# Sums by source: adding scatters of merged lanes into DRAM tables, in place of records that are scattered and read back

## The edit

A tile's 128 edges with the same source are merged first: the sources of the tile are laid along the free axis by TensorE (key_rows), compared with the sources along the partitions (same_source), and the matrix of equal pairs multiplies the hidden vectors (combine), so that each of the equal lanes holds the sum. A last column of powers of two tells the first of the equal lanes; it gets the source's row as its target, all others a spare row of their own (place). One indirect transfer per tile then adds the 128 rows to a table in DRAM. An adding scatter waits for the one before it in the same table. There is one table of 65-word rows for the edges, and four tables of 32-word rows for the neighbours, one for each tile of a round. The records, the count of edges by source ahead of the edges, the stage that sums the records, the second schedule, and the neighbours' gathers are gone. In the neighbours' stage a tile's messages come from the resident node rows by a matmul (the product of both one-hot matrices), and are scattered with the targets kept from the edge stage. The tables are set to zero early and loaded once at the end of their stage.

```diff
+TABLES = 1
+ZW = 8 * ACC
...
+            sp.wait_ge(relu_ready, NI * R)
+            for k in range(TABLES):
+                sp.wait_ge(sct[k], 16 * (U // TABLES) * NI * R)
+            half = NBP // 2
+            for m in range(2):
+                for k in range(TABLES):
+                    sp.dma_start(acc_in[k][:, m * half:(m + 1) * half, :], acc_t[k].rearrange("(p b) c -> p b c", p=P)[:, m * half:(m + 1) * half, :]).then_inc(ld_acc[m], 16)
+            for u in range(U):
+                sp.wait_ge(sct1[u], 16 * NI * R)
+                sp.dma_start(out_in[u], out_t[u].rearrange("(p b) c -> p b c", p=P)).then_inc(ld_out[u], 16)
...
-            def scatter_records(i, r):
-                pool.wait_ge(pos_ready, i * R + r + 1)
-                pool.sem_inc(pool_tick, 1)
-                pool.wait_ge(relu_ready, i * R + r + 1)
-                pool.sem_inc(pool_tick, 1)
-                for u in range(U):
-                    nc.gpsimd.indirect_dma_start(
-                        out=records, out_offset=bass.IndirectOffsetOnAxis(ap=pos[:, r, u:u + 1].bitcast(U32), axis=0),
-                        in_=rec[:, r, u, :], in_offset=None, bounds_check=end, oob_is_err=False).then_inc(sct[r], 16)
...
+            def add_sums(i, r, u, very_first):
+                v = i * R + r + 1
+                if u == 0:
+                    pool.wait_ge(pos_ready, v)
+                    pool.sem_inc(pool_tick, 1)
+                    pool.wait_ge(send_ready, v)
+                    pool.sem_inc(pool_tick, 1)
+                if not (very_first and u < TABLES):
+                    pool.wait_ge(sct[u % TABLES], 16 * ((v - 1) * (U // TABLES) + u // TABLES))
+                    pool.sem_inc(pool_tick, 1)
+                nc.gpsimd.indirect_dma_start(
+                    out=acc_t[u % TABLES], out_offset=bass.IndirectOffsetOnAxis(ap=pos[:, r, u:u + 1].bitcast(U32), axis=0),
+                    in_=send[:, r, u, 0:ACC], in_offset=None, bounds_check=end, compute_op=ALU.add).then_inc(sct[u % TABLES], 16)
...
+                        for u in range(U):
+                            if m2 < gathers:
+                                gather_t2(s + m2 // 8, m2 % 8, r2, u)
+                            add_sums(s * 8 + m, r, u, first and m == 0 and r == 0)
...
+            def add_messages(i, first, last):
+                for r in range(R):
+                    v = i * R + r + 1
+                    pool.wait_ge(msg_ready, v)
                     pool.sem_inc(pool_tick, 1)
-                    nc.gpsimd.tensor_copy(src_row[:, w, :], pairs[:, bass.ds((i * SW + w) * W, W), 0]).then_inc(src_row_copied, 1)
-                    pool.wait_ge(src_row_copied, i * SW + w + 1)
-                    pool.sem_inc(pool_tick, 1)
-                    for r in range(R):
-                        if not (first and w == 0):
-                            pool.wait_ge(ssum_ready, (i * SW + w) * R + r + 1 - R)
+                    for u in range(U):
+                        if not (first and r == 0):
+                            pool.wait_ge(sct1[u], 16 * (v - 1))
                             pool.sem_inc(pool_tick, 1)
-                        for u in POOL_HOT:
-                            ins = nc.gpsimd.tensor_scalar(s_oh[r][:, u, :], iota128[:, :], src_row[:, w, r * U + u:r * U + u + 1], None, ALU.is_equal)
-                        ins.then_inc(phot_ready, 1)
-            rounds_of(pool, NI // SW, src_one_hots)
-            pool.wait_ge(h2_written, 16)
-            behind = (W - 1 + NB) // W + 1
-            assert behind + 2 <= RING and RING % SW == 0 and RING & (RING - 1) == 0
-            def gather_h2(i, first, windows=RING):
-                for w in range(windows):
-                    k = w % SW
-                    pool.wait_ge(ld_didx[k], 16 * (i * (RING // SW) + w // SW + 1))
-                    pool.sem_inc(pool_tick, 1)
-                    if not first:
-                        pool.wait_ge(nsum_ready, R * (i * RING + w - RING + behind))
-                        pool.sem_inc(pool_tick, 1)
-                    for t in range(W):
                         nc.gpsimd.indirect_dma_start(
-                            out=h2g[:, w * W + t, :], out_offset=None, in_=h2_rows,
-                            in_offset=bass.IndirectOffsetOnAxis(ap=didx[:, k, t, 1:2].bitcast(U32), axis=0)).then_inc(gh[k], 16)
-            gather_h2(0, True)
-            with pool.Fori(1, TW // RING) as i:
-                gather_h2(i, False)
-            gather_h2(TW // RING, False, TW % RING)
+                            out=out_t[u], out_offset=bass.IndirectOffsetOnAxis(ap=pos[:, r, u:u + 1].bitcast(U32), axis=0),
+                            in_=send[:, r, u, 0:D], in_offset=None, bounds_check=end, compute_op=ALU.add).then_inc(sct1[u], 16)
+            rounds(pool, add_messages)
...
+            def combined(i, r, first):
+                v = i * R + r + 1
+                act.wait_ge(comb_ps, v)
+                act.sem_inc(act_tick, 1)
+                if not first:
+                    for k in range(TABLES):
+                        act.wait_ge(sct[k], 16 * (U // TABLES) * (v - R))
+                        act.sem_inc(act_tick, 1)
+                    act.wait_ge(pos_ready, v - R)
+                    act.sem_inc(act_tick, 1)
+                nc.scalar.activation(send[:, r, :, :].rearrange("p u c -> p (u c)"), pb[5 + r % 2][:, 0:U * REC], ACT.Copy).then_inc(send_ready, 1)
...
+            def messages(i, first, last):
+                for r in range(R):
+                    v = i * R + r + 1
+                    act.wait_ge(cm_ps, v)
+                    act.sem_inc(act_tick, 1)
+                    if not (first and r < 2):
+                        act.wait_ge(msg_ps, v - 2)
+                        act.sem_inc(act_tick, 1)
+                    nc.scalar.activation(ohd[:, r % 2, :, :].rearrange("p u n -> p (u n)"), pb[0][:, :], ACT.Copy).then_inc(cms_ready, 1)
+                    for u in range(U):
+                        if not first:
+                            act.wait_ge(sct1[u], 16 * (v - R))
+                            act.sem_inc(act_tick, 1)
+                    nc.scalar.copy(pos[:, r, :], idx_all[:, bass.ds(i * W + r * U, U)])
+                    act.wait_ge(msg_ps, v)
+                    act.sem_inc(act_tick, 1)
+                    nc.scalar.activation(send[:, r, :, 0:D], pb[5 + r % 2][:, 0:U * D].rearrange("p (u f) -> p u f", u=U), ACT.Copy).then_inc(msg_ready, 1)
+            rounds(act, messages)
...
+            def key_rows(i, r, done, free=None):
+                v = i * R + r + 1
+                pe.wait_ge(key_ready, v)
+                pe.sem_inc(pe_tick, 1)
+                if free is not None:
+                    pe.wait_ge(free, v - 1)
+                    pe.sem_inc(pe_tick, 1)
+                for u in range(U):
+                    j = bass.ds(i * W + r * U + u, 1)
+                    row = pb[4][:, u * P:(u + 1) * P]
+                    nc.tensor.matmul(row, dig_all[:, j, 0].broadcast_to([P, P]), ident128_h[:, :], start=True, stop=False)
+                    ins = nc.tensor.matmul(row, dig_all[:, j, 1].broadcast_to([P, P]), ident_h[:, :], start=False, stop=True)
+                ins.then_inc(done, 1)
...
+            def combine(i, r, first):
+                v = i * R + r + 1
+                pe.wait_ge(alike_ready, v)
+                pe.sem_inc(pe_tick, 1)
+                if not (first and r < 2):
+                    pe.wait_ge(send_ready, v - 2)
+                    pe.sem_inc(pe_tick, 1)
+                for u in range(U):
+                    ins = nc.tensor.matmul(pb[5 + r % 2][:, u * REC:(u + 1) * REC], alike[:, r % 2, u, :], rec[:, r, u, :], start=True, stop=True)
+                ins.then_inc(comb_ps, 1)
...
+                    ahead = (i, r + 1) if r < R - 1 else None if last else (i + 1, 0)
                     hidden(i, r, gathered)
-                    if r < R - 1:
-                        transposes(i, r + 1)
-                    elif not last:
-                        transposes(i + 1, 0)
-                    counts(i, r, first)
-                    if r < R - 1:
-                        expand(i, r + 1)
-                    elif not last:
-                        expand(i + 1, 0)
+                    if ahead:
+                        transposes(*ahead)
+                        key_rows(*ahead, keyrow_ps, alike_ready)
+                        expand(*ahead)
                     sums(i, r, first)
+                    combine(i, r, first)
...
+            def message_counts(i, r, first):
+                v = i * R + r + 1
+                pe.wait_ge(alike1_ready, v)
+                pe.sem_inc(pe_tick, 1)
+                if not (first and r == 0):
+                    pe.wait_ge(cms_ready, v - 1)
+                    pe.sem_inc(pe_tick, 1)
+                for u in range(U):
+                    ins = nc.tensor.matmul(pb[0][:, u * P:(u + 1) * P], ohd_h[:, r % 2, u, :], alike_h[:, r % 2, u, :], start=True, stop=True)
```

(237 more changed lines are left out.)

452 lines of the change are left out of this document (121 added, 331 removed).

## The computation

```python
src, dst = edge_index                       # dst is sorted, src is not
h = relu(layernorm(x))
fwd = concat(h[dst], h[src], edge_attr)     # 200000 x 80
bwd = concat(h[src], h[dst], edge_attr)
m = relu(concat(fwd, bwd) @ Wf1 + bf1) @ Wf2 + bf2
flow = segment_sum(m, concat(dst, src))     # 12500 x 64
x = x + relu(flow @ Wn1 + bn1) @ Wn2 + bn2
h = relu(layernorm(x))
return x + segment_sum(h[dst], src)         # neighbours
```

## The kernel as it stood

| what | before |
|---|---|
| time, median of 3 runs (lowest to highest) | 9170.66 us (9152.46 to 9171.0) |
| the profiled execution | 9159.88 us, span 9158.2 us |
| busy: PE, PEld, DVE, ACT, POOL | 4619.0, 4201.4, 3218.2, 1377.3, 5200.5 us |
| mean granted clock of TensorE | 0.583 of full speed |

### One profiled run, no edit

The page is one execution under the profiler, slowest core; times in us unless marked ns, Lnnn a source line. Parts: engine busy times, 40 slices in busy tenths (PEclk is TensorE's granted clock), DMA queues, the critical chain, the costliest instruction groups (busy, mean ns, idle before and its releaser), DMA issues. The chain is left out here.

```text
span 9158.2 us, 126454 instructions
## 1 busy us (share of the span) xinstructions
PE 4619.0 (50%) x23195; PEld 4201.4 (46%) x23196; DVE 3218.2 (35%) x15355; ACT 1377.3 (15%) x4288; POOL 5200.5 (57%) x5767
## 2 busy tenths in 40 slices
PE   3555445455555555555555556899940333333335
PEld 3444444444444444444444445799830322333325
DVE  4333333333333333333333334566620322222224
ACT  2111111111111111111111112344310000000000
POOL 2555555555555555555555554566637566666663
PEclk7656666666666666666666666555555555555555
DMA  4111111111111111111111111233211111111111
GB/s 125 32 35 31 32 31 32 31 32 31 32 32 31 31 31 32 32 31 32 31 31 31 31 32 23 53 72 72 60 15 12 10 12 12 12 12 12 12 12 13
DMA packets 1109383, 290.37 MB, mean 32 GB/s; under 512 B 992782, under 2 KB 1058701, under 8 KB 1108518
## 3 DMA queue, kind: packets, MB, share of 16 engines
q1 hardware_dynamic: 954950, 91.76, 8.2%
q0 software_dynamic: 153824, 183.68, 8.1%
q10 hardware_dynamic: 384, 12.94, 0.4%
HBM read 223.49 MB, written 82.32 MB: 33 GB/s over the span
## 5 line engine op out<-in xcount | busy, mean ns | idle before, releaser
L620 POOL DMA_INDIRECT records<-rec,pos x1664 | 1645.1, 989 | 2017.4 <-DVE pos L1251 1474.9
L674 POOL DMA_INDIRECT ring<-h_rows,didx x1568 | 1496.7, 955 | 927.3 <-issue 483.0
L610 POOL DMA_INDIRECT ring<-t_rows,sidx x1568 | 1530.9, 976 | 483.2 <-issue 478.4
L921 PE MATMUL bank<-ring,ident 128*128 x3328 | 1097.3, 433 | 874.2 <-ACT cmb L744 684.8
L1236 DVE TENSOR_TENSOR acc<-acc,bank 128x65 f32 x3328 | 734.2, 221 | 1818.5 <-remote 1097.6
L921 PEld LDWEIGHTS bank<-ring,ident 128*128 128x128 f32 x3328 | 885.4, 325 | 914.3 <-issue 904.8
L922 PE MATMUL bank<-w,cmb 113*128 113x128 f32 x3328 | 1023.3, 410 | 0.0
L1245 DVE TENSOR_TENSOR prod<-bank,q_row 128x392 f32<-128x392 f32 x416 | 235.7, 567 | 2062.7 <-remote 1842.1
L904 PE MATMUL bank<-oht,h 128*96 128x128 bf16 x1664 | 286.2, 304 | 1251.6 <-ACT oht L738 818.8
L1236 DVE TENSOR_TENSOR xs<-xs,bank 128x32 f32 x1664 | 304.6, 183 | 1699.8 <-remote 1232.4
L922 PEld LDWEIGHTS bank<-w,cmb 113*128 113x128 f32 x3328 | 886.7, 325 | 0.0
(11 more groups left out here) (209 smaller groups left out, 7111.1 us busy)
## 6 DMA issues: line engine op xcount, KB each, us to landing
ring<-records SPq DMA_DIRECT2D x104, 536.0 KB, 4.2
rec_i<-by_d_sd SPq DMA_DIRECT2D x1664, 1.0 KB
cmb<-by_d_ea SPq DMA_DIRECT2D x1664, 8.0 KB
records<-rec,pos POOLq DMA_INDIRECT x1664
ring<-t_rows,sidx POOLq DMA_INDIRECT x1568
ring<-h_rows,didx POOLq DMA_INDIRECT x1568
by_d_ea<-in_ea ACTq DMA_DIRECT2D x8, 1579.0 KB, 25.2
t_rows<-cmb SPq DMA_DIRECT2D x26, 256.0 KB, 2.2
```

Source lines behind the costliest of these rows:

```text
L610: nc.gpsimd.indirect_dma_start(out=ring[:, m * W + r * U + u, :], out_offset=None, in_=t2_rows, in_offset=bass.IndirectOffsetOnAxis(ap=sid ...
L620: nc.gpsimd.indirect_dma_start(out=records, out_offset=bass.IndirectOffsetOnAxis(ap=pos[:, r, u:u + 1].bitcast(U32), axis=0), in_=rec[:, r ...
L674: nc.gpsimd.indirect_dma_start(out=h2g[:, w * W + t, :], out_offset=None, in_=h2_rows, in_offset=bass.IndirectOffsetOnAxis(ap=didx[:, k, t ...
L921: nc.tensor.matmul(p, ident[:, :], ring[:, bass.ds(at[u], 1), :].rearrange("p a c -> p (a c)"), start=True, stop=False)
```

## Expected

The prediction took one-table adding scatters, each waiting for the last landing, to bound the edges: 190 us before them, 5870 edges, 170 table and nodes, 2410 neighbours, 60 final additions and store, 8700 us in sum; range 8200 to 9600.

## Measured

Change in run time: +11.2%.

The changed kernel takes 10198.99 us (median of 8 runs, 10175.67 to 10203.63), against 9168.47 us before (median of 8 runs, 9142.51 to 9181.26): ratio 1.1123, 95% interval 1.1107 to 1.1139. It is slower by 11%, outside the range on record and on the other side of the forecast.

The account below looks back on a forecast made before the run.

Parts of the forecast that it names:

- The records' pass falls away, some 800 us.: After the edges: reading the records back, summing them and the node network took some 800 us; the records' pass goes whole.
- The edges turn into a serial chain, one scatter, its landing, the next, with the gather hidden in the wait.: Edges: with one table each adding scatter waits for the last to land; 3.53 us per tile, the gather issued meanwhile.
- The landing is 2.25 us, and 0.30 us goes before each issue.: Edges: an adding scatter lands in an estimated 2.25 us, above the 1.68 us bounding a plain landing; 0.30 us precedes issues.
- The strongest way to the other side: Edges: landing takes 2.8 us, so 4.08 us per tile, 6790 us, kernel 9620 us; slower in any way had chance 0.30.
- An adding scatter is issued in 0.98 us, as the plain one was.: Both stages: GpSimd's issue of each adding scatter was taken as 0.98 us, with 0.30 us before it.
- The edges take 5870 us.: Edge stage: 1664 tiles at 3.53 us each (0.30 + 0.98 us plus a 2.25 us landing), 5870 us.
- The neighbours take 5.8 us per round of four tiles, held by the chain through TensorE and ScalarE; 2410 us.: Neighbours' stage: four tables give each landing 5.1 us; with the counts-to-messages chain 5.8 us, 416 rounds, 2410 us.
- The rest, 420 us: Outside both scatter stages: 190 us before the edges, 170 for table loading and nodes, 60 for adding tables and storing.

## Review

### Why the prediction was wrong

The main cause of the loss is the price of an adding scatter, paid in series in the edges: 1.57 us of issue on GpSimd, then 2.40 us until it has landed and the next one to the same table is issued. That is 3.97 us per tile, and the edges took 6772 us where 5631 were taken before. In the neighbours' stage the issue alone paces: 1.86 us per tile, 3092 us where 2395 were taken before. The two losses, 1141 and 697 us, outweigh the 803 us saved by the records' pass. Two runs test this. With two tables in turn in the edges, and nothing else altered, the edges took 5155 us and the kernel 8586.83 us, 0.9364 of the time before, where it took 10198.99 us with one table. With scatters that overwrite in place of adding it took 8319.64 us.

- **The records' pass falls away, some 800 us.** Right. From the last edge scatter to the first transfer of the neighbours it was 927 us before and is 124 us after.
- **The edges turn into a serial chain, one scatter, its landing, the next, with the gather hidden in the wait.** Right in kind. GpSimd's idle time ahead of the edges' scatters was put down to the scatter before for 1981.7 us, to the positions from VectorE for 13.7 us only, where 1474.9 us were put down to the positions before. The Trainium skill, DMA: Bandwidth & Descriptors, section "Rules for kernel authors", says why the wait cannot simply be dropped: an accumulating transfer reads its destination and writes it later, and another write to the same bytes that lands in between is lost. No run here tried that; a second table hid the wait instead.
- **The landing is 2.25 us, and 0.30 us goes before each issue.** Near. The trace has 2.40 us in all from the end of one issue to the next, where the sum had 2.55. The strongest way to the other side that was named, a landing of 2.8 us, did not happen, and the kernel was slower than that way would have made it (9620 us).
- **An adding scatter is issued in 0.98 us, as the plain one was.** This is the step that failed, in both stages. It takes 1569 ns in the edges and 1554 ns in the neighbours. The row it was taken from was a plain scatter's, and nothing in the trace before held an adding one. Made plain, at the same targets and waits, the same scatters took 1011 and 982 ns, and the kernel 8319.64 us: the addition, issue and landing together, is worth 1879 us of 10198.99.
- **The edges take 5870 us.** They took 6772, 4.07 us a tile in place of 3.53: 0.59 us more per issue, 0.15 us less to wait, and about 0.1 us, on the average, of longer gaps in some tiles.
- **The neighbours take 5.8 us per round of four tiles, held by the chain through TensorE and ScalarE; 2410 us.** Wrong for the same reason. Four issues of 1.554 us, with 0.304 us of idle time before each, are 7.43 us, times 416 rounds 3092 us, which is what was measured. Four tables did hide the landing: GpSimd waited 0.6 us for it there in the whole stage. The 5.8 us themselves had no row behind them, and no run confirms them: with plain scatters the stage took 2691 us, 6.5 us per round, with 588.1 us of GpSimd's time spent waiting for ScalarE's messages. Even so it was longer than the 2395 us of the gathers before.
- **The rest, 420 us: what stands ahead of the edges, the table's loading with the node network, and the last additions with the store.** It took 335. The two stages missed by 902 and 682 us; 902 + 682 - 85 = 1499 us is the distance from 8700 us to the 10199 measured.

So the direction hung on one duration. With 0.98 us in place of 1.57 and the landing as measured, the edges would be 0.59 x 1664 = 982 us shorter, and the neighbours 401 us (2691 for 3092, from the plain scatters): an estimate of 10199 - 982 - 401 = 8816 us, ahead of the 9168 before. At its true price the serial chain needed the second table, which lets an issue of one transfer cover the landing of the other: 1.57 + 0.30 + 0.98 + 0.30 = 3.15 us per tile by the measured durations, 3.17 in the timeline of the kernel with two tables.

What stays open: the runs show that the longer issue belongs to the addition and not to the target, the row's width or the bounds check, but not what GpSimd does in the extra time. And with plain scatters VectorE and ScalarE show waits in the neighbours' stage that no local engine ended (1587.5 and 1590.8 us in total), and the kernel before has such waits in its edges (1842.1 us ahead of the positions). The kernel with adding scatters has none among its longest waits. Their cause was not tried, so what held the messages of the plain form back is not shown.

### What to carry to other kernels

Price an adding indirect transfer by itself; the row of a plain one is not a stand-in. Where each must wait for the one before, count issue plus landing per transfer, and give the sums as many tables as it takes for the issues to cover the landing: here two in place of one made 1612 us of difference. After that GpSimd's issue time was the floor in this kernel, 1.86 us for each adding scatter. Half the rows in each saved only 0.13 us of issue, so fewer of them would be the next thing to try; no run tried it.

### What the runs showed of the hardware

- An adding scatter of 128 rows takes 1.55 to 1.57 us to issue at 128 or 260 bytes a row, a plain one 0.98 to 1.01 us; with 64 rows the adding one takes 1.42 to 1.44 us. Some 0.30 us stand before each issue that waits for nothing.
- It leaves more packets on the queue. Of 156896 packets with plain scatters, all 4896 indirect transfers have 32 each (a few besides); with the addition there are 529632, so that an adding scatter has (529632 - 1568 x 32) / 3328 = 144, and with half the rows (316640 - 1568 x 32) / 3328 = 80: one for each row and 16 more. The packets alone do not price the issue: a line through 1569 ns at 144 and 1442 ns at 80 gives 1347 ns at 32 packets, where the plain scatter takes 1011.
- From the end of the issue to the next dependent issue it is 2.40 us for the adding scatter, 2.25 us with half its rows, and 2.03 us for the plain one. Two adding scatters to different tables overlap: with two tables in turn, successive ones started 1.85 and 2.09 us apart, less than an issue and its landing together.
- The Trainium skill, DMA: Bandwidth & Descriptors, section "Anatomy of one DMA — SWDGE (gpsimd) path", gives a fixed part of about 2.0 us, setup included, for a transfer that GpSimd issues. Counted with their issue, from one issue's start to that of the next dependent one, the scatters here take longer, 3.00 us plain and 3.95 us adding, and for them the measurement decides.
